# Dense pass of a graph network: the second layer norm from the mean square alone

## The chip, the cores and the metric

The kernel runs on one core of a Trainium2 chip. Times are device microseconds (us) of one execution. Three timed runs of the kernel before took 5510.80, 5531.01 and 5538.85 us; the median is 5531.01 us.

## The reference, cut to what matters

Four graph layers with a residual and a layer norm each run over 50,000 nodes of 128 features, with 25,000 edges. The change concerns the nodes on which an edge brings nothing: for them the first three layers are dense.

```python
def _layernorm(x, axis=-1, eps=1e-05):
    m = jnp.mean(x, axis=axis, keepdims=True)
    v = jnp.var(x, axis=axis, keepdims=True)
    return (x - m) / jnp.sqrt(v + eps)
...
x = _layernorm(x + GIN(x))        # two MLPs of two products each, and a last product
x = _layernorm(x + RGCN(x))       # zero without an edge: the norm is applied twice
x = _layernorm(x + GCN(x))        # GCN(x) is the bias alone without an edge
x = _layernorm(x + GAT(x))        # three layers, each h @ W, attention, its own norm
```

For a node without an edge the third line is `layernorm(x + bias)`, where `x` is already a normed row. This norm is the one that the change touches; the text calls it the second norm, and the doubled norm of the first two lines the first.

## The kernel before, in words

The kernel is a chain of phases with a barrier behind each: weights, segments, edge terms, the dense pass, GIN (two), RGCN, GCN, and three GAT layers of three phases. `phase_weights` loads and folds the weights; its DVE copies the transposed GCN weight from PSUM to `wg` (line 297) and leaves the GCN bias `bg` as it was loaded.

`phase_dense` takes all nodes in 98 groups of 512 rows (128 partitions of 4 rows). It is a software pipeline written out by hand: in step i every engine does its part of several groups, each with a lag. In the order of its program, an engine's step i does this:

- PE: `p_b` of group i-1 (line 856), transposes of `x` of group i (861), half of `p_o` of group i-2 (843), transposes of `ht` (867), half of `p_c` (851), `p_a` of group i (873), the other half of `p_c`, transposes of `x3` of group i-7 (879), the other half of `p_o`, `p_h` of group i-7 (1665).
- ACT: `ht` (905), `xt` (909), `x1` of group i-4, four instructions (763), first `hh` (898), `ha` (920), second `hh`, `x3t` of group i-7 (925), `x3` of group i-6, four instructions of scale and shift (763), the root `rs` of group i-3 (935), the root `rs2` of group i-5 (939).
- DVE: `r` = `p_o` + `x` of group i-3 (985), rows of group i-8 out of `p_h` (1684, two), `r` + bias (990), shift `nb` of group i-4 (757), statistics of `r` (741, four), `v` = scaled `x1` + `bg` of group i-5 (1002, four), aggregates (746, four), shift `nb2` of group i-6 (757), `h1` (1013), the small chain to `inv` of group i-3 (750 to 971), and, mixed into it, statistics, aggregates, sum with epsilon and reciprocal of `v` of group i-5 (741, 746, 750, 753), which give `inv2`.
- SP issues the load of `x` and four stores per step. POOL gathers rows of edges and scatters slot numbers for later phases beside all this, up to about 1190 us.

Each engine executes its instructions in order. `p_o` is one PSUM bank: the first half of `p_o` in PE's step i waits for `dve_r` of group i-3, the `r` at the head of DVE's step i:

```python
pe.wait_ge(s["act_c"], 2 * (i - 1))
wait(pe, s["dve_r"], i - 2)
```

`norm_part`, `norm_shift` and `norm_apply` (lines 735 to 765) are the helpers of the norms; other phases use them too.

Of the kernel before, what the change touches and what calls it, by code (L numbers as in the profile page):

```python
# [56 lines left out]
def live(k, u, lag, count):  # L57

    return not isinstance(k, int) or 0 <= UN * k + u - lag < count
# [37 lines left out]
class Net:  # L97
# [115 lines left out]
    def phase_weights(self):  # L213
        nc, a = self.nc, self.a
        ctx, sb, ps, sem = self.scope("wt")
        with ctx:
# [3 lines left out]
            we = sb("we", [D, 3, D]); prod = sb("prod", [D, 3, 3, D]); wraw = sb("wraw", [D, 3, D])  # L220
            bl = sb("bl", [128, 3, D]); begin = sb("begin", [1, 1]); gcol = sb("gcol", [D, 3]); mean = sb("mean", [128, 3, 3]); bcol = sb("bcol", [D, 2]); spread = sb("spread", [D, 4, D])
            ones = sb("ones", [128, 128])
            p_t = ps("p_t"); p_w = ps("p_w"); p_b = ps("p_b"); p_c = ps("p_c"); p_x = ps("p_x")
            loaded, ready, folded, turned, kept, made = (
                sem("loaded"), sem("ready"), sem("folded"), sem("turned"), sem("kept"), sem("made"))
            zeroed, stored, centred, columns = sem("zeroed"), sem("stored"), sem("centred"), sem("columns")
# [48 lines left out]
            @block.vector  # L275
            def _(dve):
                dve.wait_ge(loaded, 16 * len(loads))
                dve.wait_ge(ready, 5)

                for n, (w, v) in enumerate(((wraw, asr), (wraw, adr), (we, aer))):  # L280
                    nc.vector.tensor_tensor(prod[:, n], w[:], v[:], ALU.mult).then_inc(folded, 1)
                nc.vector.memset(self.wx[:], 0.0).then_inc(folded, 1)
                nc.vector.memset(self.cx[:], 0.0).then_inc(folded, 1)
                dve.wait_ge(folded, 5)
                nc.vector.tensor_copy(self.wx[:, :, 0:D], wraw[:]).then_inc(folded, 1)
                nc.vector.tensor_reduce(self.wx[:, :, D], prod[:, 0], AXX, ALU.add).then_inc(folded, 1)
                nc.vector.tensor_reduce(self.wx[:, :, D + 2], prod[:, 1], AXX, ALU.add).then_inc(folded, 1)
                nc.vector.tensor_reduce(self.ve[:], prod[:, 2], AXX, ALU.add).then_inc(folded, 1)

                for n, c in enumerate((b2b[:, 0:1], b2b[:, 1:2], bcol[:, 0:1], bcol[:, 1:2])):  # L290
                    if n == 3:
                        dve.wait_ge(stored, 16)
                    nc.vector.tensor_scalar(spread[:, n], ones[:], c, None, ALU.mult).then_inc(folded, 1)

                dve.wait_ge(turned, 1)
                nc.vector.tensor_copy(w2bt[:].rearrange("p a b -> p (a b)"), p_t[:]).then_inc(kept, 1)
                nc.vector.tensor_copy(self.wg[:], p_b[:, 0:D]).then_inc(kept, 1)

                nc.vector.memset(self.mean_col[:], 1.0 / D).then_inc(kept, 1)
                nc.vector.tensor_scalar(self.wgam[:], self.ident[:], -1.0 / D, gcol[:, 2:3], ALU.add, ALU.mult).then_inc(kept, 1)  # L300

                dve.wait_ge(made, 1)
                nc.vector.tensor_copy(self.wc[:].rearrange("p a b -> p (a b)"), p_w[:, 0:2 * D]).then_inc(kept, 1)
                nc.vector.tensor_tensor(self.bc[:], p_w[:, 2 * D:3 * D], self.bc[:], ALU.add).then_inc(kept, 1)
                nc.vector.tensor_copy(self.cx[:, 1:3, :], p_c[:, 0:2 * XW].rearrange("p (a b) -> p a b", a=2)).then_inc(kept, 1)
                for l in (1, 2):
                    nc.vector.tensor_scalar(self.wx[:, l, :], self.wx[:, l, :], gcol[:, l - 1:l], None,
                                            ALU.mult).then_inc(kept, 1)
                dve.wait_ge(kept, 9)
                nc.vector.tensor_tensor(self.cx[:, :, 0:D], self.cx[:, :, 0:D], bl[:], ALU.add).then_inc(kept, 1)  # L310
                nc.vector.tensor_tensor(self.ca[:], self.cx[:, :, D], self.cx[:, :, D + 2], ALU.add).then_inc(kept, 1)
                nc.vector.tensor_reduce(mean[:, 0, :], self.wx[:, :, 0:D], AXX, ALU.add).then_inc(kept, 1)
                nc.vector.tensor_reduce(mean[:, 2, 0:1], self.bet[:], AXX, ALU.add).then_inc(kept, 1)
                dve.wait_ge(kept, 13)
                nc.vector.tensor_reduce(mean[:, 1, :], self.cx[:, :, 0:D], AXX, ALU.add).then_inc(kept, 1)
                dve.wait_ge(kept, 14)
                nc.vector.tensor_scalar(mean[:, 0:2, :], mean[:, 0:2, :], 1.0 / D, None, ALU.mult).then_inc(kept, 1)
                nc.vector.tensor_scalar(mean[:, 2, 0:1], mean[:, 2, 0:1], 1.0 / D, None, ALU.mult).then_inc(kept, 1)
                dve.wait_ge(kept, 16)
                over = lambda n: mean[:, n, :].rearrange("p (l o) -> p l o", o=1).to_broadcast([128, 3, D])  # L320
                nc.vector.tensor_tensor(self.wx[:, :, 0:D], self.wx[:, :, 0:D], over(0), ALU.subtract).then_inc(kept, 1)
                nc.vector.tensor_tensor(self.cx[:, :, 0:D], self.cx[:, :, 0:D], over(1), ALU.subtract).then_inc(centred, 1)
                nc.vector.tensor_scalar(self.bet[:], self.bet[:], mean[:, 2, 0:1], None, ALU.subtract).then_inc(kept, 1)
                dve.wait_ge(columns, 1)
                nc.vector.tensor_copy(self.cxt[:], p_x[:, 0:3 * D].rearrange("p (l f) -> p l f", l=3)[:, :, 0]).then_inc(kept, 1)
# [446 lines left out]
    def phase_dense(self):  # L772
# [4 lines left out]
        with ctx:  # L777
# [2 lines left out]
            h1 = sb("h1", [128, 2, G4, H])  # L780
            r = sb("r", [128, 2, G4, D]); x1 = sb("x1", [128, 2, G4, D]); v = sb("v", [128, 2, G4, D])
            x3 = sb("x3", [128, 2, G4, D]); x3t = sb("x3t", [D, GN]); h0 = sb("h0", [128, 2, G4, XW])
            st = sb("st", [128, G4, 6]); st2 = sb("st2", [128, G4, 6])
            mv = sb("mv", [128, UN, G4, 2]); mv2 = sb("mv2", [128, UN, G4, 2])
            inv = sb("inv", [128, UN, 2, G4]); rs = sb("rs", [128, UN, 2, G4]); nb = sb("nb", [128, UN, G4])
            inv2 = sb("inv2", [128, UN, G4]); rs2 = sb("rs2", [128, UN, G4]); nb2 = sb("nb2", [128, UN, G4])
            p_x, p_a, p_b, p_c0, p_c1, p_o = (ps(n) for n in ("p_x", "p_a", "p_b", "p_c0", "p_c1", "p_o"))
            p_h = ps("p_h", (128, 2, 512))
            arrived = [sem(f"arrived{u}") for u in range(UN)]
            out2, out3, outx, outh = ([sem(f"{n}{u}") for u in range(2)] for n in ("out2_", "out3_", "outx_", "outh_"))  # L790
            names = ("pe_xt", "act_xt", "pe_a", "act_a", "pe_b", "act_b", "pe_h1", "dve_h1", "pe_c", "act_c",
                     "pe_o", "dve_r", "dve_inv", "act_rs", "dve_nb", "act_x1", "dve_v", "dve_inv2", "act_rs2",
                     "dve_nb2", "act_x3", "pe_x3t", "act_x3t", "pe_h0", "dve_h0", "link1", "link2", "cleared")
            s = {n: sem(n) for n in names}
            last_rows = (N - (DG - 1) * GN) // G4
            block = ctx.enter_context(nc.Block())
# [93 lines left out]
            def _(act):  # L890
                def step(k, u):
# [9 lines left out]
                    if live(k, u, 1, DG):  # L901
                        act.wait_ge(s["pe_b"], i)
                        wait(act, s["pe_c"], 2 * (i - 1))
                        wait(act, s["pe_h1"], i - 1)
                        nc.scalar.activation(ht[:], p_b[0:H, :], ACT.Relu, bias=self.b1b[:]).then_inc(s["act_b"], 1)
                    if live(k, u, 0, DG):
                        act.wait_ge(s["pe_xt"], i + 1)
                        wait(act, s["pe_a"], i)
# [16 lines left out]
                        nc.scalar.activation(x3t[:], p_x[:], ACT.Copy).then_inc(s["act_x3t"], 1)  # L925
                    if live(k, u, 6, DG):
                        w = (u - 6) % UN
                        act.wait_ge(s["dve_nb2"], i - 5)
                        self.stored(act, outx, k, u, 6)
                        wait(act, s["pe_x3t"], i - 7)  # L930
                        self.norm_apply(x3[:, w % 2], v[:, w % 2], rs2[:, w], nb2[:, w]).then_inc(s["act_x3"], 1)
                    if live(k, u, 3, DG):
                        w = (u - 3) % UN
                        act.wait_ge(s["dve_inv"], i - 2)
                        nc.scalar.activation(rs[:, w], inv[:, w], ACT.Sqrt).then_inc(s["act_rs"], 1)
                    if live(k, u, 5, DG):
                        w = (u - 5) % UN
                        act.wait_ge(s["dve_inv2"], i - 4)
                        nc.scalar.activation(rs2[:, w], inv2[:, w], ACT.Sqrt).then_inc(s["act_rs2"], 1)

                steps(act, DG, 7, step, 3)

            @block.vector
            def _(dve):
                link1 = Chain(dve, s["link1"], 7)
                link2 = Chain(dve, s["link2"], 3)

                def step(k, u):
                    i = UN * k + u
# [20 lines left out]
                                link1(nc.vector.tensor_scalar(inv[:, w3, 1], inv[:, w3, 1], EPS, None, ALU.add))  # L970
                                nc.vector.reciprocal(inv[:, w3, 1], inv[:, w3, 1]).then_inc(s["dve_inv"], 1)

                    def stats2(n):
                        if live(k, u, 5, DG):
                            if n == 0:
                                dve.wait_ge(s["dve_v"], i - 4)
                            last = self.norm_part(n, lambda j: v[:, w5 % 2, j, :], st2, mv2[:, w5], inv2[:, w5], link2)
                            if n == 3:
                                last.then_inc(s["dve_inv2"], 1)

                    if live(k, u, 3, DG):
                        link1.group(i - 3)
# [20 lines left out]
                                                               in1=self.bg[:], op0=ALU.mult, op1=ALU.add)  # L1003
                        m.then_inc(s["dve_v"], 1)
                    stats1(1)
                    if live(k, u, 6, DG):
                        w = (u - 6) % UN
                        dve.wait_ge(s["act_rs2"], i - 5)
                        self.norm_shift(mv2[:, w], rs2[:, w], nb2[:, w]).then_inc(s["dve_nb2"], 1)
                    if live(k, u, 1, DG):  # L1010
                        dve.wait_ge(s["pe_h1"], i)
                        self.stored(dve, out2, k, u, 1)
                        nc.vector.tensor_copy(h1[:, (u - 1) % 2].rearrange("p a b -> p (a b)"), p_b[:, 0:G4 * H]).then_inc(s["dve_h1"], 1)
                    stats1(2)
                    stats2(0)
                    stats1(3)
                    stats2(1)
                    stats2(2)
                    stats2(3)

                steps(dve, DG, 8, step, 3)

# [1454 lines left out]
```

## Time and profile before

The profiled execution took 5553.85 us and its span is 5552.2 us.

| engine | busy us | share of the span |
|---|---|---|
| PE | 3666.9 | 66% |
| PEld | 2734.9 | 49% |
| DVE | 2575.4 | 46% |
| ACT | 2560.9 | 46% |
| POOL | 2366.9 | 43% |

PE is TensorE's matmuls, PEld its weight loads, DVE VectorE, ACT ScalarE, POOL GpSimd, SP the engine that issues most transfers. These shares are means over phases with different limits. The dense pass lies between about 205 and 1490 us of the span; the timeline lists start, length, engine, line, operation and tiles, and in brackets the idle time before and what ended it. PEclk is the granted TensorE clock as a share of 2.4 GHz (0.50 is 1.2 GHz).

### The profile page before, as it was taken

The page shows a single profiled execution, that of the slowest core. Times are in us where ns is not written, and L with a number is a line of the kernel's source. Part 1 is how long each engine was busy: PE and PEld are TensorE (multiplying, and loading weights), DVE is VectorE, ACT ScalarE, POOL GpSimd, SP SyncE. Part 2 cuts the span into 40 slices and gives each one's busy share as a digit, 9 for nine tenths or more (in the row PEclk, how much of TensorE's full clock was granted, in tenths as well). Part 3 has the DMA queues.
Part 4 walks back from the last instruction along what each step waited for, and adds up shares of the span by engine and source line. Part 5 has one row for each costly group of instructions (what it writes and reads, how often), then busy time and mean ns, then how long its engine had stood idle before and what let it go on. Part 6 is the DMA issues. An engine that isn't in the chain of part 4 may idle for free. (4 is left out here: it accounts for less than half of the span.)

```text
span 5552.2 us, 88365 instructions
## 1 busy us (share of the span) xinstructions
PE 3666.9 (66%) x20581; PEld 2734.9 (49%) x20581; DVE 2575.4 (46%) x9637; ACT 2560.9 (46%) x6549; POOL 2366.9 (43%) x2825
## 2 busy tenths in 40 slices
PE   3512998799867789778577306864068631599786
PEld 1100554455523356544366306863068631598786
DVE  4201775568611344489666202483024830366642
ACT  1100775578622445556455204573046730387564
POOL 0476556640275155367555571004710047100576
PEclk9655997899855878899799657986579875699555
DMA  2222555334311223334467325654256542365332
GB/s 77 79 55 69 192 193 123 90 120 143 115 33 39 70 84 102 98 121 156 117 152 156 104 63 163 197 178 119 63 155 208 170 129 59 120 230 194 118 118 69
DMA packets 401415, 671.76 MB, mean 121 GB/s; under 512 B 80944, under 2 KB 129560, under 8 KB 401292
## 3 DMA queue, kind: packets, MB, share of 16 engines
q1 hardware_dynamic: 326892, 548.40, 31.0%
q0 software_dynamic: 74400, 121.97, 10.1%
q8 instruction: 46, 0.75, 0.1%
q14 instruction: 77, 0.63, 0.0%
HBM read 378.44 MB, written 295.77 MB: 121 GB/s over the span
## 5 line engine op out<-in xcount | busy, mean ns | idle before, releaser
L660 POOL DMA_INDIRECT msgs<-t_gat,row_i x600 | 568.5, 947 | 1131.9 <-POOLq L123 940.0
L1672 PE MATMUL n_p_q<-mean_col,n_sq 128*128 128x1 f32 x2352 | 301.1, 249 | 504.4 <-issue 448.3
L1672 PEld LDWEIGHTS n_p_q<-mean_col,n_sq 128*128 128x128 f32 x2352 | 308.2, 204 | 509.6 <-issue 509.6
L2040 DVE RECIPROCAL n_inv<-n_sd 128x4 f32<-128x4 f32 x294 | 51.8, 176 | 983.0 <-issue 680.9
L2011 ACT ACTIVATE n_sd<-n_p_q,eps 128x4 f32<-128x4 f32 x294 | 77.6, 264 | 684.4 <-DMA t_gat<-gc_h 331.3
L2005 ACT ACTIVATE n_nt<-n_p_t,cxt 128x512 f32<-128x512 f32 x294 | 200.9, 683 | 207.9 <-PE n_p_t L1967 56.8
L843 PE MATMUL de_p_o<-wc,de_hh 128*128 128x128 f32 x1568 | 229.6, 294 | 98.6 <-DVE de_r L985 70.6
L1665 PE MATMUL n_p_h<-wx,n_nt 128*128 128x132 f32 x1568 | 228.2, 292 | 81.8 <-issue 69.9
L652 POOL DMA_INDIRECT de_g_ring<-in_x,de_g_stage_x x200 | 195.1, 976 | 189.3 <-DMA t_xd<-de_g_ring 124.6
L652 POOL DMA_INDIRECT g_ring<-t_h,g_g_stage x200 | 196.5, 982 | 165.1 <-PE g_p_s L1038 110.7
L843 PEld LDWEIGHTS de_p_o<-wc,de_hh 128*128 128x128 f32 x1568 | 211.1, 209 | 109.0 <-issue 109.0
L898 ACT ACTIVATE de_hh<-de_p_c,b2a 128x512 f32<-128x512 f32 x196 | 134.1, 684 | 262.6 <-remote 199.2
L1665 PEld LDWEIGHTS n_p_h<-wx,n_nt 128*128 128x128 f32 x1568 | 207.8, 204 | 86.5 <-issue 73.8
L652 POOL DMA_INDIRECT gc_ring<-t_x,gc_g_stage x200 | 192.2, 961 | 125.2 <-remote 55.2
L2286 POOL TENSOR_TENSOR a_x<-a_x,bet 128x512 f32<-128x512 f32 x50 | 64.6, 1293 | 420.0 <-DMA a_x<-t_x 419.5
L1511 PE MATMUL rg_p_b<-bases,rg_gt 128*128 128x512 f32 x400 | 209.0, 627 | 48.1 <-issue 27.1
L2293 POOL DMA_INDIRECT out_rows<-a_res,a_stage x200 | 197.9, 989 | 96.6 <-issue 88.9
L851 PE MATMUL de_p_c<-de_ht,w2a 64*128 64x512 f32 x392 | 238.4, 691 | 0.0
L697 POOL DMA_INDIRECT t_where<-de_g_stage_id,de_g_stage_own x200 | 197.7, 989 | 89.7 <-issue 81.3
L1967 PE MATMUL n_p_t<-ident,n_h 128*128 128x128 f32 x1176 | 200.7, 296 | 45.6 <-issue 22.9
L652 POOL DMA_INDIRECT g_g_rows<-t_where,g_g_stage x200 | 192.5, 963 | 78.2 <-issue 76.1
L652 POOL DMA_INDIRECT rg_ring<-t_x,rg_g_stage x200 | 200.2, 1001 | 59.5 <-issue 54.6
(378 smaller groups left out, 10519.3 us busy)
## 6 DMA issues: line engine op xcount, KB each, us to landing
n_h<-t_gat SPq DMA_DIRECT2D x294, 264.0 KB
t_gat<-n_hn SPq DMA_DIRECT2D x196, 264.0 KB
t_x<-de_x SPq DMA_DIRECT2D x196, 256.0 KB
a_h<-t_gat SPq DMA_DIRECT2D x150, 264.0 KB
t_gat<-a_hn SPq DMA_DIRECT2D x100, 264.0 KB
t_gat<-de_h SPq DMA_DIRECT2D x98, 264.0 KB
g_xd<-t_xd SPq DMA_DIRECT2D x100, 256.0 KB
n_x<-t_x SPq DMA_DIRECT2D x98, 256.0 KB
```

The costliest lines, as they stand in the source:

```text
L652: nc.gpsimd.indirect_dma_start(out=ring[:, u, j, 0:width], out_offset=None, in_=table, in_offset=bass.IndirectOffsetOnAxis(ap=stage[:, u, ...
L660: self.nc.gpsimd.indirect_dma_start(out=self.msgs[:, c, 0:width], out_offset=None, in_=table, in_offset=bass.IndirectOffsetOnAxis(ap=idx[: ...
L697: nc.gpsimd.indirect_dma_start(out=self.where, out_offset=bass.IndirectOffsetOnAxis(ap=stage_own[:, u, j:j + 1], axis=0), in_=stage_id[:, ...
L843: m = nc.tensor.matmul(p_o[:, j * D:(j + 1) * D], hh[:, u % 2, t, j * D:(j + 1) * D], self.wc[:, t, :], start=(t == 0), stop=(t == 1))
L851: nc.tensor.matmul((p_c0, p_c1)[t][:], self.w2a[:, t * D:(t + 1) * D], ht[:], start=True, stop=True).then_inc(s["pe_c"], 1)
L898: nc.scalar.activation(hh[:, (u - 1) % 2, t, :], (p_c0, p_c1)[t][:], ACT.Relu, bias=self.b2a[:, t:t + 1]).then_inc(s["act_c"], 1)
L1511: nc.tensor.matmul(p_b[j][:], gt[:, (u - 1) % 2, j * D:(j + 1) * D], self.bases[:].rearrange("i b o -> i (b o)"), start=True, stop=True).t ...
L1665: last = self.nc.tensor.matmul(p_h[:, j // 2, (j % 2) * XW:(j % 2 + 1) * XW], xt[:, j * D:(j + 1) * D], self.wx[:, layer, :], start=True, ...
L1672: last = self.nc.tensor.matmul(p_q[:, j:j + 1], sq[:, j * D:(j + 1) * D], self.mean_col[:], start=True, stop=True)
L1967: t = nc.tensor.transpose(p_t[:, w, j * D:(j + 1) * D], h[:, (u - 1) % UN, j, 0:D], self.ident[:])
L2005: nc.scalar.activation(nt[:, w], p_t[:, w], ACT.Identity, bias=self.cxt[:, layer:layer + 1]).then_inc(s["act_t"], 1)
L2293: nc.gpsimd.indirect_dma_start(out=self.out, out_offset=bass.IndirectOffsetOnAxis(ap=stage[:, u, j:j + 1], axis=0), in_=res[:, u, j, :], i ...
```

## The change

The mean of every row of `x1` is zero after a norm. If the GCN bias has mean zero too, so has `v`, and the second norm needs the mean square alone. `phase_weights` therefore takes the row means off `wg` and off `bg`. In the dense pass the second norm becomes: ACT squares `v` of group i-5 into `sq` (one instruction of 128x512, last in its step); DVE sums each row of `sq` (one instruction), scales and adds epsilon, takes the reciprocal, as the last work of its step; ACT's root `rs2` stands behind `ht` of the next step; `x3` is a copy with scale, without shift. `nb2`, `st2` and `mv2` go.

```diff
 phase_weights, DVE:
-                nc.vector.tensor_copy(self.wg[:], p_b[:, 0:D]).then_inc(kept, 1)
+                nc.vector.tensor_reduce(mean2[:, 0:1], p_b[:, 0:D], AXX, ALU.add).then_inc(even, 1)
+                nc.vector.tensor_reduce(mean2[:, 1:2], self.bg[:], AXX, ALU.add).then_inc(even, 1)
+                dve.wait_ge(even, 2)
+                nc.vector.tensor_scalar(mean2[:], mean2[:], 1.0 / D, None, ALU.mult).then_inc(even, 1)
+                dve.wait_ge(even, 3)
+                nc.vector.tensor_scalar(self.wg[:], p_b[:, 0:D], mean2[:, 0:1], None, ALU.subtract).then_inc(kept, 1)
+                nc.vector.tensor_scalar(self.bg[:], self.bg[:], mean2[:, 1:2], None, ALU.subtract).then_inc(even, 1)
...
 phase_dense, ACT's step:
                         nc.scalar.activation(ht[:], p_b[0:H, :], ACT.Relu, bias=self.b1b[:]).then_inc(s["act_b"], 1)
+                    if live(k, u, 6, DG):
+                        w = (u - 6) % UN
+                        act.wait_ge(s["dve_inv2"], i - 5)
+                        nc.scalar.activation(rs2[:, w], inv2[:, w], ACT.Sqrt).then_inc(s["act_rs2"], 1)
...
                     if live(k, u, 6, DG):
                         w = (u - 6) % UN
-                        act.wait_ge(s["dve_nb2"], i - 5)
+                        act.wait_ge(s["act_rs2"], i - 5)
...
-                        self.norm_apply(x3[:, w % 2], v[:, w % 2], rs2[:, w], nb2[:, w]).then_inc(s["act_x3"], 1)
+                        for j in range(G4):
+                            last = nc.scalar.activation(x3[:, w % 2, j, :], v[:, w % 2, j, :], ACT.Copy, scale=rs2[:, w, j:j + 1])
+                        last.then_inc(s["act_x3"], 1)
...
                     if live(k, u, 5, DG):
-                        w = (u - 5) % UN
-                        act.wait_ge(s["dve_inv2"], i - 4)
-                        nc.scalar.activation(rs2[:, w], inv2[:, w], ACT.Sqrt).then_inc(s["act_rs2"], 1)
+                        act.wait_ge(s["dve_v"], i - 4)
+                        wait(act, s["dve_ss"], i - 5)
+                        nc.scalar.activation(sq[:], v[:, (u - 5) % 2], ACT.Square).then_inc(s["act_sq"], 1)
...
 phase_dense, DVE's step:
-                    def stats2(n):
+                    def stats2():
                         if live(k, u, 5, DG):
-                            if n == 0:
-                                dve.wait_ge(s["dve_v"], i - 4)
-                            last = self.norm_part(n, lambda j: v[:, w5 % 2, j, :], st2, mv2[:, w5], inv2[:, w5], link2)
-                            if n == 3:
-                                last.then_inc(s["dve_inv2"], 1)
+                            dve.wait_ge(s["act_sq"], i - 4)
+                            nc.vector.tensor_reduce(ss[:, w5], sq[:], AXX, ALU.add).then_inc(s["dve_ss"], 1)
+                            self.hold(dve, (s["dve_ss"], i - 4))
+                            link2.put(nc.vector.tensor_scalar(ss[:, w5], ss[:, w5], 1.0 / D, EPS, ALU.mult, ALU.add))
+                            link2.last()
+                            nc.vector.reciprocal(inv2[:, w5], ss[:, w5]).then_inc(s["dve_inv2"], 1)
...
-                    if live(k, u, 6, DG):
-                        w = (u - 6) % UN
-                        dve.wait_ge(s["act_rs2"], i - 5)
-                        self.norm_shift(mv2[:, w], rs2[:, w], nb2[:, w]).then_inc(s["dve_nb2"], 1)
...
                     stats1(2)
-                    stats2(0)
                     stats1(3)
-                    stats2(1)
-                    stats2(2)
-                    stats2(3)
+                    stats2()
```

## Rows read from the trace of the kernel before

**Rows 1.** Busy time by engine in three stretches: PE, PEld, DVE, ACT, POOL, clock.

```profile
560.00:900.00 340.00, 325.40 (x1663) 190.57 (x1662) 257.30 (x1275) 257.61 (x604) 184.97 (x238) 0.97 0.58 191
900.00:1195.00 295.00, 223.98 (x969) 128.38 (x968) 151.29 (x749) 153.90 (x352) 205.83 (x289) 0.80 0.41 90
1195.00:1440.00 245.00, 245.00 (x1296) 143.93 (x1295) 200.78 (x1013) 205.51 (x473) 0.00 (x0) 1.00 0.42 143
```

**Rows 2.** The same view for line 985 alone: DVE's `r`, one per group.

```profile
205.00:560.00 355.00, 3.46 (x5) 0.50 0.23 65
560.00:900.00 340.00, 26.19 (x38) 0.97 0.58 191
900.00:1195.00 295.00, 15.20 (x22) 0.80 0.41 90
1195.00:1440.00 245.00, 20.06 (x29) 1.00 0.42 143
1440.00:1490.00 50.00, 2.73 (x4) 0.80 0.35 128
```

**Rows 3.** Timeline, about one step at 1236 us: start, length, engine, line.

```profile
1236.25 1.06 PE L843 MATMUL de_p_o<-wc,de_hh 128*128 128x128 f32 x8
...
1240.70 0.69 ACT L898 ACTIVATE de_hh<-de_p_c,b2a 128x512 f32<-128x512 f32 x1 [0.37 <-PE de_p_c L851]
...
1240.86 0.17 DVE L750 TENSOR_SCALAR de_inv<-de_mv 128x4 f32<-128x4 f32 x1
...
1241.06 0.18 DVE L753 RECIPROCAL de_inv<-de_inv 128x4 f32<-128x4 f32 x1
...
1241.37 0.60 ACT L925 ACTIVATE de_x3t<-de_p_x 128x512 f32<-128x512 f32 x1
...
1241.86 1.64 ACT L763 ACTIVATE de_x<-de_v,de_nb,de_rs 128x128 f32<-128x128 f32 x4
...
1242.18 0.69 DVE L985 TENSOR_TENSOR de_r<-de_p_o,de_x 128x512 f32<-128x512 f32 x1 [0.94 <-PE de_p_o L843]
...
1243.40 0.20 ACT L935 ACTIVATE de_rs<-de_inv 128x8 f32<-128x8 f32 x1
...
1243.50 0.19 ACT L939 ACTIVATE de_rs<-de_inv 128x4 f32<-128x4 f32 x1
...
1244.61 1.06 PE L843 MATMUL de_p_o<-wc,de_hh 128*128 128x128 f32 x8
```

**Rows 4.** Timeline, beginning of the step that follows.

```profile
1244.36 0.68 ACT L905 ACTIVATE de_ht<-de_p_b,b1b 64x512 f32<-64x512 f32 x1 [0.67 <-PE de_p_b L856]
...
1244.51 0.15 DVE L757 SCALAR_TENSOR_TENSOR de_nb<-de_mv,de_rs 128x4 f32<-128x4 f32 x1
...
1245.42 1.64 ACT L763 ACTIVATE de_x<-de_r,de_nb,de_rs 128x128 f32<-128x128 f32 x4
...
1248.52 0.18 DVE L971 RECIPROCAL de_inv<-de_inv 128x4 f32<-128x4 f32 x1
```

**Rows 5.** Groups of instructions by line: busy, mean ns | idle before, releaser.

```profile
L288 DVE TENSOR_REDUCE ve<-wt_prod 128x3 f32<-128x384 f32 x1 | 0.5, 542 | 0.0
...
L2016 ACT ACTIVATE n_sqy<-n_p_y 128x512 f32<-128x512 f32 x98 | 58.5, 597 | 55.4 <-DMA g_g_rows<-t_where,g_g_stage 22.6 <-PE n_p_y L1987 21.9 <-issue 10.9
...
L2356 ACT ACTIVATE a_sq<-a_tt,cxt 128x512 f32<-128x512 f32 x150 | 106.2, 708 | 0.0
...
L2361 ACT ACT_TABLE_LOAD x3 | 3.8, 1283 | 0.1
...
L303 DVE COPY wc<-wt_p_w 128x256 f32<-128x256 f32 x1 | 0.4, 423 | 3.5 <-PE wt_p_c L345 3.5
```

**Rows 6.** Timeline of ACT in the last phase.

```profile
5301.45 1.26 ACT L2380 ACTIVATE a_res<-a_y,a_inv 128x128 f32<-128x128 f32 x4
```

**Rows 7.** Busy time by engine in one stretch of the edge-term phase, columns as before.

```profile
90.00:115.00 25.00, 18.61 (x72) 6.06 (x72) 12.78 (x12) 7.17 (x12) 0.00 (x0) 1.00 0.45 131
```

More of the change, by code:

```diff
@@ L222, in phase_weights @@
             ones = sb("ones", [128, 128])
-            p_t = ps("p_t"); p_w = ps("p_w"); p_b = ps("p_b"); p_c = ps("p_c"); p_x = ps("p_x")
+            p_t = ps("p_t"); p_w = ps("p_w"); p_b = ps("p_b"); p_c = ps("p_c"); p_x = ps("p_x"); mean2 = sb("mean2", [128, 2]); even = sem("even")
             loaded, ready, folded, turned, kept, made = (
@@ L782, in phase_dense @@
             x3 = sb("x3", [128, 2, G4, D]); x3t = sb("x3t", [D, GN]); h0 = sb("h0", [128, 2, G4, XW])
-            st = sb("st", [128, G4, 6]); st2 = sb("st2", [128, G4, 6])
-            mv = sb("mv", [128, UN, G4, 2]); mv2 = sb("mv2", [128, UN, G4, 2])
+            st = sb("st", [128, G4, 6]); sq = sb("sq", [128, G4, D]); ss = sb("ss", [128, UN, G4])
+            mv = sb("mv", [128, UN, G4, 2])
             inv = sb("inv", [128, UN, 2, G4]); rs = sb("rs", [128, UN, 2, G4]); nb = sb("nb", [128, UN, G4])
-            inv2 = sb("inv2", [128, UN, G4]); rs2 = sb("rs2", [128, UN, G4]); nb2 = sb("nb2", [128, UN, G4])
+            inv2 = sb("inv2", [128, UN, G4]); rs2 = sb("rs2", [128, UN, G4])
             p_x, p_a, p_b, p_c0, p_c1, p_o = (ps(n) for n in ("p_x", "p_a", "p_b", "p_c0", "p_c1", "p_o"))
@@ L792, in phase_dense @@
                      "pe_o", "dve_r", "dve_inv", "act_rs", "dve_nb", "act_x1", "dve_v", "dve_inv2", "act_rs2",
-                     "dve_nb2", "act_x3", "pe_x3t", "act_x3t", "pe_h0", "dve_h0", "link1", "link2", "cleared")
+                     "act_sq", "dve_ss", "act_x3", "pe_x3t", "act_x3t", "pe_h0", "dve_h0", "link1", "link2", "cleared")
             s = {n: sem(n) for n in names}
@@ L945, in _ @@
                 link1 = Chain(dve, s["link1"], 7)
-                link2 = Chain(dve, s["link2"], 3)
+                link2 = Chain(dve, s["link2"], 1)
                 def step(k, u):
```

## The prediction

> **What bounds the kernel now.** I began with the busy table of the page: no engine is above 66% over the whole span, so the dense pass has to be read by itself. Cutting it into stretches by what POOL does beside it [rows 1] and counting DVE's `r`, one per group [rows 2], gives five parts. Up to 560 us five groups pass in 355 us at a clock of 0.50: the pass is starved, and no compute engine matters. In 560 to 900 (call it B) 38 groups pass, 340/38 = 8.95 us each, with PE at 325.40 of 340. In 900 to 1195 (C) there are 22, 13.41 us each, PE at 223.98 of 295: it is held up by something outside. In 1195 to 1440 (D) there are 29, and PE is busy for 245.00 of 245 us at a clock of 1.00, while DVE stands at 200.78 (82%) and ACT at 205.51 (84%). Four more `r` fall into the drain. So where the pass runs free, PE is the bound, and the work that the change takes off DVE is not what the time waits for.
>
> The timeline of one step in D shows how much room the other engines have [rows 3]. PE's `p_o` starts at 1236.25 and, a step later, at 1244.61: a step is 8.36 us. I count from that first `p_o` as 0. ACT's second `hh` starts at +4.45, when PE's `p_c` releases it; then nothing on ACT waits: `x3t` +5.12, `x3` +5.61, `rs` +7.15, `rs2` +7.25. DVE's `r` of the coming step starts at +5.93 and ends at +6.62, and `p_o`, which must wait for it, starts at +8.36. So `r` has 1.74 us to spare. That slack is the number on which this case turns: DVE finishes its step (its last reciprocal at 1241.06 is +4.81) before ACT finishes its own, because nothing in DVE's step waits for the end of ACT's.
>
> **The change part by part.** *The new wait.* DVE's last work in step i, the row sum, waits for `sq` of the same group, which is ACT's last work in the same step i. Behind that wait on DVE stands the whole next step, and its head is `r`, for which PE's `p_o` waits. So there is a new loop through three engines, once per step: `p_o` and what follows it on PE, up to `p_c`; ACT's `hh`, `x3t`, `x3`, `rs`, `sq`; DVE's sum, scaling, reciprocal, `r`; `p_o` again. Its length:
> - Up to the start of `x3` on ACT: 5.61, as before [rows 3].
> - `x3` now has no shift. Four scale-only copies take 1.26 [rows 6], four with a shift 1.64 [rows 3], so `rs` starts 0.38 earlier, at 5.61 + 1.54 - 0.38 = 6.77 and `sq` 0.10 later (the distance of `rs2` from `rs`), at 6.87.
> - `sq` is 128x512 from SBUF without bias. Not in the trace; between a square from PSUM without bias (0.597) and one from SBUF with bias (0.708) [rows 5]. I take 0.65, the middle, as it shares one feature with each. End at 7.52.
> - The row sum reads 512 elements. The nearest row sums 384 in 0.542 [rows 5]; that is the lower end, 0.542 x 512/384 = 0.72 the upper. I take 0.70, since most of such an instruction grows with its elements. With 0.04 for the hand-over from ACT (an estimate; DVE's own, 1240.86 + 0.17 to 1241.06, is 0.03) it ends at 8.26.
> - Scaling starts 0.03 later, the reciprocal 0.20 behind it as today [rows 3]; `r` needs nothing of the reciprocal and starts some 0.10 behind its start: 8.59. Its 0.69 end at 9.28, and `p_o` starts at 9.32.
>
> The loop is 9.32 us against PE's 8.36: PE would idle 0.96 us per step just ahead of `p_o`. Ends: 9.11 (`sq` 0.60, sum 0.54), so +0.75; 9.76 (0.71, 0.73, and 0.1 more at each of four hand-overs), so +1.40.
>
> *Does anything else become late?* `rs2` stands ahead of `xt` and waits for the reciprocal, which ends at 7.52 + 0.04 + 0.70 + 0.03 + 0.20 + 0.18 = 8.67; `ht` ends at 8.11 + 0.68 = 8.79 [rows 4], so it covers that. `nb` comes 2.33 behind the start of `r` (1244.51 - 1242.18) of which 0.35 were a wait for `p_h` that a late `r` no longer meets; `x1` would start about 10.65, +1.33 in its own step, and with its 1.64 [rows 4], `hh` and `ha` (0.69 and 0.68) ACT is at 4.34 when `p_c` releases the second `hh` at 4.45. It just fits, with 0.11 to spare; beyond that every delay of `x1` goes into the loop. The chain that ends in `inv` (1248.52 + 0.18 is 6.52 behind the start of `r`) is done long before `rs`.
>
> *Costs of nothing.* In `phase_weights` DVE gets four short instructions more, under 1.5 us with their waits (a sum of 384 takes 0.54), and DVE stands idle 3.5 us right behind them for PE's products, L303 [rows 5]; without that cover it would be those 1.5 us, once. Square needs no table of its own: it runs in a loop beside the root in a later phase, with three loads of 1.283 us in all at L2361 and 98 squares at L2016 [rows 5]. The loads and stores of SP keep their places; the store of `x3` follows `x3`, which is not later within its step.
>
> *The sum.* B, where POOL's work sets the end and not the groups: a step becomes 8.95 + 0.96 = 9.91 (its stalls of 0.59 over 8.36 come from outside and stay), 340/9.91 = 34.3 groups, 3.7 fewer. C: half of 0.96, since PE waits there a quarter of the time, 13.89 per group, 21.2, 0.8 fewer. These 4.5 groups come later, at 9.32 each: 42 us. D and the drain: 33 x 0.96 = 32 us. Together about +73 us. On the profiled execution's own 5553.85 that is 5627. That execution lies 0.4% above the median of the runs; on the median it is 5531 + 73 = **5604 us**, +1.3%. Low end: B and C absorb all, D costs 33 x 0.75 = 25 us. High end: at +1.40, B loses 5.1 groups and C, fully exposed, 2.1, each 9.76, and D 46: 116 us.
>
> **A rule against this reading.** DVE's step loses four statistics, four aggregates and a shift and gains one sum. The Trainium skill ("VectorE: DVE Perf Modes", Rules for kernel authors) advises for chained vector operations to minimise the number of operations, not the semaphores; by that the change gains, as in the third rival. Here the row with `r` at +5.93 says that the place of one wait outweighs nine instructions.
>
> **The rivals.**
> 1. *More of it shows*: hand-overs of 0.14 rather than 0.04, or `x1` late by more than its 0.11. For it: B has stalls that DVE's and ACT's slack swallows now. Against: in D the hand-overs are short. 5531 + 116 = 5647.
> 2. *Mostly hidden*: the loop binds in D only, and the stalls of B and C leave time enough for DVE to catch up. For it: 26% of C's time is PE's idling. Against: B has hardly 5%. 5531 + 25 = 5556, which counts as no change.
> 3. *Faster*: DVE's lighter step lets B and C recover from stalls sooner, and the sum finds `sq` done because ACT, 16% idle in D, runs ahead. B at 8.36 per group gives 2.7 groups more (22 us), C perhaps one more (10 us): 5531 - 32 = 5499. It decides if ACT's step ends over 0.96 us earlier than I have it; against it is that the second `hh` is released by PE, so ACT can't run ahead.
> 4. *The clock falls*: idling in each step could bring the granted clock to 1.2 GHz, and D and the drain would take twice as long, 33 x 8.36 = 276 us more: over 5800. Against: in the edge-term phase PE is busy for 18.61 of 25 us, idle between all its groups, at a clock of 1.00 [rows 7]. The Trainium skill ("TensorE: Matmul & The Clock Gate", A second HAM failure mode: psum-queue depth-cycling) tells of a kernel whose PE idled briefly between groups of matmuls and whose clock went up and down; the edge-term row stands against it here.
>
> **How the numbers follow.** Forecast 0.68 (its own range 5575 to 5630), first rival 0.13, second 0.12, third 0.05, fourth 0.02. A difference under 0.5%, 28 us, can't be told from none; the forecast and rivals 1 and 4 lie above it: slower 0.83, same 0.12, faster 0.05. The range leaves out the third rival, the fourth and the outer parts of the first and second: 5550 to 5655.
>
> **What would show it.** In D of the changed kernel: `p_o` to `p_o` 9.32 us; PE idle 0.96 ahead of `p_o`, released by DVE's `r`, and busy for about 90% at a clock of 1.00; DVE idle ahead of the row sum, released by ACT's square; about 34 `r` in B. I am wrong if `p_o` still follows its neighbour without a gap, if the gap stands elsewhere (ahead of `p_a` it would be `rs2`), or if the clock in D is below 1.00.

## The result and the profile after

Ten runs of the changed kernel have a median of 5623.21 us (5595.75 to 5646.59), ten of the kernel before, on the same chip, 5538.89 us. The ratio is 1.0149, 95% interval 1.0121 to 1.0177: 1.5% slower, +84 us, where +73 was forecast. The profiled execution has a span of 5641.6 us.

The same cut of the dense pass as [rows 1], in the changed kernel (PE, PEld, DVE, ACT, POOL busy, clock, DMA share, GB/s):

```profile
560.00:900.00 340.00, 302.33 (x1532) 173.70 (x1532) 217.37 (x900) 249.01 (x592) 180.10 (x234) 0.98 0.56 181
900.00:1195.00 295.00, 235.29 (x1016) 133.42 (x1014) 147.43 (x608) 166.75 (x393) 208.30 (x291) 0.85 0.45 93
1195.00:1440.00 245.00, 220.10 (x1083) 126.94 (x1082) 150.02 (x628) 176.67 (x419) 0.84 (x1) 0.95 0.34 119
```

In the last stretch, D, PE is busy for 220.10 of 245 us instead of 245.00, and DVE and ACT, which the change was to unload and load, are both further from full than before: no engine is full any more. The clock of D is 0.95, where it was 1.00. `r` alone, as in [rows 2] (busy and count):

```profile
560.00:900.00 340.00, 23.90 (x35) 0.98 0.56 181
900.00:1195.00 295.00, 15.74 (x23) 0.85 0.45 93
1195.00:1440.00 245.00, 16.41 (x24) 0.95 0.34 119
```

35 groups in B against 38, 23 in C against 22, 24 in D against 29. The timeline of one step in D answers [rows 3] line by line (start, length):

```profile
1311.75 1.13 PE L849 MATMUL de_p_o<-wc,de_hh 128*128 128x128 f32 x8 [1.01 <-DVE de_r L998]
...
1316.27 0.69 ACT L904 ACTIVATE de_hh<-de_p_c,b2a 128x512 f32<-128x512 f32 x1 [0.37 <-PE de_p_c L857]
...
1316.86 0.60 ACT L935 ACTIVATE de_x3t<-de_p_x 128x512 f32<-128x512 f32 x1
...
1317.35 1.26 ACT L942 ACTIVATE de_x<-de_v,de_rs 128x128 f32<-128x128 f32 x4
...
1318.52 0.19 ACT L947 ACTIVATE de_rs<-de_inv 128x8 f32<-128x8 f32 x1
...
1318.62 0.61 ACT L951 ACTIVATE de_sq<-de_v 128x512 f32<-128x512 f32 x1
...
1319.27 0.69 DVE L988 TENSOR_REDUCE de_ss<-de_sq 128x4 f32<-128x512 f32 x1 [3.00 <-ACT de_sq L951]
...
1320.06 0.17 DVE L990 TENSOR_SCALAR de_ss<-de_ss 128x4 f32<-128x4 f32 x1
...
1320.26 0.18 DVE L992 RECIPROCAL de_inv<-de_ss 128x4 f32<-128x4 f32 x1
1320.36 0.67 DVE L998 TENSOR_TENSOR de_r<-de_p_o,de_x 128x512 f32<-128x512 f32 x1
...
1321.18 1.13 PE L849 MATMUL de_p_o<-wc,de_hh 128*128 128x128 f32 x8 [0.92 <-DVE de_r L998]
```

Read it downwards and it is the loop: `p_o` at 0, `rs` at +6.77, `sq` +6.87, the sum +7.52 after DVE has sat idle for 3.00 us, `r` +8.61, the next `p_o` +9.43, released by DVE's `r`. Before, `r` was at +5.93.

### The profile page after: what moved, and what is told of

It reads as the page before. It is cut to its first block and busy times, and to the rows that moved or that the text cites. A ratio compares the mean times of both kernels' runs of the same rounds, so it can differ in the third digit from the quotient of the medians.

```text
span 5641.6 us, 87528 instructions
## 1 busy us (share of the span) xinstructions
PE 3703.8 (66%) x20581; PEld 2757.2 (49%) x20581; DVE 2522.5 (45%) x8857; ACT 2585.0 (46%) x6647; POOL 2365.1 (42%) x2825
## 5 line engine op out<-in xcount | busy, mean ns | idle before, releaser
L988 DVE TENSOR_REDUCE de_ss<-de_sq 128x4 f32<-128x512 f32 x98 | 67.2, 686 | 366.1 <-ACT de_sq L951 244.0
```

## The experiments

Ratios are to the kernel before on the same chip in the same job; sum_late, r_first, half_row and wait_only ran on a chip on which it took 5632.81 us, sum_twice, shift_dropped, r_first_again and changed_again on one with 5537.37. The step is the mean distance of one `r` from the next in D over whole groups of four steps; it is 8.30 us in the kernel before.

**The same instructions, the sum elsewhere (sum_late).**

```diff
 DVE's step
                         self.norm_shift(mv[:, w], rs[:, w, 0], nb[:, w]).then_inc(s["dve_nb"], 1)
+                    stats2()      # now of group i-6
...
-                    stats2()
 ACT's step: rs2 of group i-6 from behind ht to just ahead of x3
```

> The changed kernel with the same instructions, but DVE takes the row sum of group i-6 (squared by ACT in its step before) behind the shift nb of its step, and ACT's root rs2 stands ahead of x3. Nothing at DVE's head waits for the end of ACT's step. Theory (one loop through PE, ACT and DVE, 9.3 us long, held the step up): the gap ahead of p_o goes, the step in the stretch without POOL falls from 9.6 to PE's own 8.3 us, the clock stays at 1.00, and the whole is within 0.3% of the kernel before, about 85 us under the changed one. Rival (the new instructions themselves cost, wherever they stand: ACT has 0.27 us more per step): the step stays above 9 us and the time above +1%. Rival (fewer DVE operations pay once the wait is gone): 30 us under the kernel before.

Measured: 0.9990 (0.9957 to 1.0023), step 8.30. PE in D, columns as above:

```profile
1195.00:1440.00 245.00, 245.00 (x1304) 145.23 (x1304) 184.64 (x763) 212.97 (x504) 0.00 (x0) 1.00 0.42 143
```

PE is full again at a clock of 1.00, with ACT busier than before (212.97 against 205.51 of 245) and DVE less (184.64 against 200.78). All the new work is in this kernel; the loss is not. So the loss lay in the place of the wait, and the lighter DVE step gives nothing either: both rivals fall.

**`r` ahead of the sum, nothing else (r_first, r_first_again).**

```diff
 DVE's step
                         nc.vector.tensor_tensor(r[...], p_o[:], x[...], ALU.add).then_inc(s["dve_r"], 1)
+                    stats2()      # now of group i-6
                     rows_out(0)
...
-                    stats2()
```

> The changed kernel with one move: r of the coming group stands ahead of the row sum on DVE, everything else as in the changed kernel. Theory: p_o is no longer late by r, but nb still stands behind the sum, and x1, hh, ha, hh, x3t, x3, rs, sq follow it on ACT: a second loop of about 8.55 us from the end of sq to the end of the next sq. The step should be 8.5 to 8.7 us, ACT idle ahead of x1 by nb, and the time +0.2 to +0.5% over the kernel before. Rival (the wait for ACT costs the same wherever it stands in DVE's step): the step stays at 9.6 us and the time at +1.5%.

Measured: 0.9972 (0.9943 to 1.0001), step 8.36. One instruction moved, and the loss is gone. The numbers I gave were wrong, though: I had expected a step of 8.5 to 8.7 and a time 0.2 to 0.5% over the kernel before. The second loop is there, as the waits between 1240 and 1430 us show (engine and line, waited for: us in total, times, longest):

```profile
DVE de_ss L989 <- ACT de_sq L951: 20.4, 23, 1.0
...
ACT de_x L769 <- DVE de_nb L763: 16.3, 23, 0.9
```

DVE still waits for the square and ACT for `nb`, 0.7 to 0.9 us a step, but the loop they form is 8.3 long, not 8.55: from the start of `x1` to that of `x3t` ACT took 3.31 us (1295.93 to 1299.24 in its timeline), where the full lengths of the four pieces of work (1.65, 0.67, 0.67 and 0.69) add up to 3.68. In this stretch ACT starts each some 0.1 us before the one ahead has ended.

> The move of r ahead of the row sum once more, with more runs: its step was 8.36 us, 0.06 over PE's own, and the time 0.28% under the kernel before, with an interval that just reaches 1. Theory: no gain where PE is the bound, so 0.997 to 1.002. Rival (the lighter DVE step pays in the stretches that stall, once the wait is out of the way): 0.997 or less with an interval below 1.

Measured: 1.0003 (0.9972 to 1.0034). No gain over the kernel before, then; neither move makes a version that beats it.

**Half of the row (half_row).**

```diff
-nc.scalar.activation(sq[:], v[:, (u - 5) % 2], ACT.Square)
+nc.scalar.activation(sq[:, :, 0:D // 2], v[:, (u - 5) % 2, :, 0:D // 2], ACT.Square)
-nc.vector.tensor_reduce(ss[:, w5], sq[:], AXX, ALU.add)
+nc.vector.tensor_reduce(ss[:, w5], sq[:, :, 0:D // 2], AXX, ALU.add)
```

> The changed kernel, but the square and the row sum take only the first 64 of 128 columns (half of the second norm's mean square is left out). Theory: each us taken out of the loop comes off the step. Square 0.61 to about 0.40, sum 0.69 to 0.35: the step falls from 9.6 to about 9.05 us, the gap of PE to about 0.6 us, and the three steps at half the clock go, as the longest gaps do. Time about +0.8% over the kernel before. Rival (the cost is the hand-over itself, not the length of what stands in the loop): step 9.6, +1.5%.

Measured: 1.0053 (1.0019 to 1.0087), step 9.11. The square took 0.40 instead of 0.61 and the sum 0.42 instead of 0.69, 0.48 less together; the step fell from 9.58 to 9.11, by 0.47. The gap of PE ahead of `p_o` is 0.43 to 0.85 us. The whole is 0.5% over the kernel before, where I had expected 0.8% to remain. The slow steps did not all go:

```profile
1195.00:1440.00 245.00, 228.13 (x1157) 131.55 (x1156) 156.56 (x684) 180.47 (x447) 1.43 (x2) 0.98 0.37 127
...
1200.65 1.97 PE L879 MATMUL de_p_a<-de_xt,w1a 128*64 128x512 f32 x2
```

The step at the edge of D (`r` at 1193.85 and 1208.87) has `p_a` at half the clock; PE also waited 2.95 us for ACT's `ht` in it, a stall that isn't the loop's. The 33 steps behind it, up to the drain, are all at full clock.

**The sum twice (sum_twice).**

```diff
+nc.vector.tensor_reduce(twice[:], sq[:], AXX, ALU.add)
 nc.vector.tensor_reduce(ss[:, w5], sq[:], AXX, ALU.add).then_inc(s["dve_ss"], 1)
```

> The changed kernel with the row sum done twice (the first result is thrown away): the loop is 0.6 us longer. Theory: the step grows by the same 0.6, from 9.6 to 10.2 us, PE idles 1.9 us per step instead of about 1.3; if it was the longest of these gaps that brought the clock down in three steps of the changed kernel, more steps run at 1.2 GHz now, each some 4 us longer: +2.5 to +4% over the kernel before in all, with a granted clock under 0.95 in the stretch without POOL. Rival (those three steps have another cause): the clock stays at 0.95 or more and the time is near +2.1%.

Measured: 1.0309 (1.0268 to 1.0350), step 10.18, so 0.60 more, as much as the second sum takes from start to start. D (columns as above):

```profile
1195.00:1440.00 245.00, 212.23 (x997) 122.61 (x996) 151.76 (x599) 164.75 (x386) 0.00 (x0) 0.91 0.32 109
```

The clock is 0.91. Three steps of D (14.24, 14.37 and 14.47 us) are 4 us longer than the others. The rival's time and clock (+2.1%, 0.95 or more) did not come, but three slow steps in D are hardly more than the two in D of the changed kernel. With half_row this is the straight line of a loop: 0.48 out, 0.47 less; 0.60 in, 0.60 more.

**The wait alone (wait_only).**

```diff
 kernel before, end of DVE's step
                     stats2(3)
+                    if live(k, u, 5, DG):
+                        dve.wait_ge(s["act_rs2"], i - 4)
```

> The kernel before with the wait alone added: at the end of its step DVE waits for ACT's root rs2 of the same step, and has no work behind that wait but the next step. Theory: rs2 ends 7.44 us behind p_o, r would start at 7.5 and end at 8.2, p_o could start at 8.3, PE's own step: no cost but some tenths of a us where the loop of the program turns (every fourth step), so within 0.3% of the kernel before. Rival (a wait for the end of ACT's step is what costs, and the 1.1 us of sum, scaling and reciprocal behind it do not matter): +1% or more.

Measured: 1.0042 (1.0011 to 1.0073), step 8.49 (8.86, 8.48, 8.30, 8.30). A small cost where I had expected at most 0.3%; 0.19 per step, most of it in one step of four. The wait that is now ahead of `r`, between 1240 and 1430 us:

```profile
DVE de_r L985 <- ACT de_rs L939: 37.5, 23, 2.0
```

DVE waits 37.5 us in 23 steps, 1.6 each, and the step loses 0.19 by it. Of the 1.28 us per step that the changed kernel loses, the bare wait explains 0.19; the rest is the work that stands behind it ahead of `r`, which takes 1.09 from the start of the sum to that of `r` (+7.52 to +8.61 above).

**The parts without a new wait (shift_dropped).** The kernel before with the centred weight and bias, `x3` as a copy with scale, no `nb2`; statistics as before.

```diff
 kernel before, ACT's step
-self.norm_apply(x3[:, w % 2], v[:, w % 2], rs2[:, w], nb2[:, w]).then_inc(s["act_x3"], 1)
+for j in range(G4):
+    last = nc.scalar.activation(x3[:, w % 2, j, :], v[:, w % 2, j, :], ACT.Copy, scale=rs2[:, w, j:j + 1])
+last.then_inc(s["act_x3"], 1)
```

> The kernel before with the parts of the change that bring no new wait: centred weight and bias in the first phase, x3 as a scale-only copy, no shift nb2; the statistics of v stay on DVE. ACT has 0.38 us less per step, DVE 0.07. Theory: PE sets the step, 8.3 us as before, time within 0.3% of the kernel before. Rival (less work on ACT and DVE lets the pass recover from its stalls): 0.4% faster or more. Rival (the first phase costs): over 0.3% slower.

Measured: 1.0012 (0.9983 to 1.0041), step 8.30. Less work on ACT and DVE, no time: PE is busy for 245.00 of the 245 us of D, as before, and sets the step.

**The changed kernel again (changed_again).**

> The changed kernel itself, beside the two moves on the same chip. Theory: +1.2 to +1.8% over the kernel before, the step 9.6 us, and again a few whole steps at 1.2 GHz, each behind one of the longest gaps of PE, where the program's loop turns. Rival (the three steps were an accident of one execution): none of them.

Measured: 1.0132 (1.0083 to 1.0180), step 9.58, and one step of D took 13.30 us (`r` at 1356.75 and 1370.05), behind one of the longest gaps of PE (1.33 us), where the program's loop turns. A slow step is no accident of one execution, though there was one here where I had expected a few.

## Why the prediction was right, and where it missed

**The mechanism.** The new wait closes a loop through PE, ACT and DVE that is longer than PE's step: the timeline shows each of its hand-overs, and moving either the sum or `r` out of it takes the loss away. The signs that the prediction named are there but for the clock: PE idles 0.92 to 1.33 us ahead of `p_o` (0.96 was forecast) and is busy for 90% of D, DVE waits for the square, and B has 35 `r`.

**The terms of the loop.** `sq` was put at +6.87 and is at +6.87; it took 0.61 (0.65 was assumed), the sum 0.69 (0.70); `r` was put at +8.59 and is at +8.61. That `r` fits so well is in part luck: the square and the sum end 0.05 earlier than assumed, and the scaling follows the sum by 0.10 instead of 0.03. `x1` stayed out of the loop: ACT's second `hh` still waited 0.37 for `p_c`. Two things were missed behind `r`. From the end of `r` to `p_o` it is 0.15, not 0.04: 9.43 instead of 9.32. And in one step of four DVE idles 0.40 us ahead of `r`, waiting for nothing that the profile shows (`issue`):

```profile
1301.37 0.69 DVE L998 TENSOR_TENSOR de_r<-de_p_o,de_x 128x512 f32<-128x512 f32 x1 [0.40 <-issue]
```

The four steps are 9.43, 9.45, 9.54 and 9.92 us, mean 9.58. The pattern has the period of the program's loop, which is written out for four steps; that DVE's turn of the loop is what lasts 0.40 is argued from that period alone. Before, DVE had 0.94 to 1.14 us of idle time ahead of `r`, enough to hide it; wait_only shows the same rise in one step of four. Before's step, too, was read off one of four unequal ones, 8.36; the mean is 8.30. So the loss per step is 1.28, not 0.96. The upper end of the loop, 9.76, was added up wrongly: its own terms give 9.81, a loss of 1.45 instead of 1.40.

**The clock.** This step of the prediction missed. A falling clock was the fourth rival at 0.02, for all steps, and a clock below 1.00 in D was named as a sign of being wrong; D stands at 0.95. It fell in three of the 32 steps between 1201 us and the drain:

```profile
1314.11 1.07 PE L879 MATMUL de_p_a<-de_xt,w1a 128*64 128x512 f32 x2
...
1378.79 2.08 PE L849 MATMUL de_p_o<-wc,de_hh 128*128 128x128 f32 x8 [1.33 <-DVE de_r L998]
...
1383.22 1.97 PE L879 MATMUL de_p_a<-de_xt,w1a 128*64 128x512 f32 x2
```

The same two matmuls take 1.07 in an ordinary step and 1.97 in this one: a whole step at 1.2 GHz, 13.9 us long, and then 2.4 GHz again. The others run from `r` at 1220.65, in D, and at 1459.73, behind it (13.60 and 13.72). All three begin behind a gap of 1.32 or 1.33 us of PE, the longest kind, where the loop turns; of the seven such gaps between 1215 and 1500 us the other four are followed by steps at full clock. A fourth slow step is the first of the drain: `p_o` starts at 1521.63 behind a gap of 1.50, and from `r` to `r` it takes 11.14 us, where the same step at full clock takes 8.25 in changed_again.

The Trainium skill ("TensorE: Matmul & The Clock Gate", A second HAM failure mode: psum-queue depth-cycling) tells of a PE that idles briefly between groups of matmuls and of a clock that goes up and down with it. The prediction set this aside for [rows 7]; this trace agrees with the page in those three steps of 32. They cost 3 x 4.2 = 13 us and the one in the drain 3, 16 us that no term of the sum held.

The fall goes with PE's gaps: the kernel before, sum_late, r_first, r_first_again, shift_dropped and wait_only, in which PE is busy for at least 241.99 of the 245 us of D, have no `p_a` at half the clock from 1200 us to the drain. That the gaps are the cause is argued from this. Why the clock fell behind these gaps and not the others stays open. Their length alone does not tell: sum_twice, with gaps of 1.5 to 1.9 us in its ordinary steps, had three slow steps in D, one of them behind 1.51 us and not where the loop turns.

**The sum.** POOL's first instruction of the next phase marks the end of the dense pass: 1489.15 us before, 1565.01 after, 75.9 later. At 1195 us the changed kernel was 2 groups behind, not 4.5: B lost 3 (3.7 were forecast), but C lost none and passed one more (0.8 fewer were forecast). 2 x 9.58 = 19 where I had 42. The 33 groups of D and the drain cost 33 x 1.28 = 42 where I had 32, and the slow steps 16: 77 in all. That the forecast of 73 met this is luck in part, misses of opposite sign: 23 us too much ahead of D, 26 too little behind it.

This account is of one execution of each kernel, and such pairs scatter. By 1195 us the profiles of the kernels with a step of 8.30 to 8.36 had passed 63 to 67 groups, and their passes ended between 1470.58 and 1500.88 us; the changed kernel had passed 63 in this profile and 61 in changed_again (34 in B, 22 in C), whose pass ended at 1575.20. So the loss per step, 1.28 in both, is shown; the size of the term for B and C is not, nor whether C's own stalls leave room for the loop. The other 13 us between the two profiles lie behind the dense pass, in phases that the change doesn't touch; runs of one kernel spread by 50 us.

**The other rivals.** The first (hand-overs of 0.14 and more of it exposed) was half right: one hand-over was that long. The second could hold for C alone, where the profile shows no loss. The third needed ACT to run ahead; sum_late, with eight operations fewer on DVE (nine gone, one new) and the wait out of the way, gains nothing either, since PE bounds the pass. The advice of the Trainium skill to minimise the number of operations ("VectorE: DVE Perf Modes", Rules for kernel authors) brought nothing here: with eight fewer the time is 1.0149 of the kernel before in the changed kernel and 0.9990 in sum_late.

## What to carry to other kernels

Before work is moved to another engine, ask what stands behind the new wait in the order of the engine that now waits: here the head of DVE's next step, with 1.74 us to spare and 2.68 asked of it. Walk the loop of one step through the engines by start times; if it is longer than the bound engine's step, either put the waiting work behind what others wait for, or let it take the data of the step before. Fewer instructions on an engine with idle time bought nothing here by themselves.

## What was not expected of the hardware

PE idled 0.9 to 1.3 us ahead of `p_o` in the ordinary steps of 9.6 us, and now and then the granted clock stood at 1.2 GHz for a whole step behind such a gap: in three of 32 steps up to the drain in one profile of the changed kernel, in one of 34 in the other. With gaps of 0.43 to 0.85 us it did so in none of 33 (half_row, from 1209 us on). The sum over 512 elements took 0.69 us, over 256 it took 0.42.
